# Staging two pairs of batches through a three-part kernel (mixture of experts, linear attention, windowed layers), one core of Trainium2

## The edit

Each engine gets a list of its own, so that a stage can stand in another place on each. Routing, the scatter, the lists of expert tiles and the gather are made once for each pair (23 tiles each, 46 in all), in DRAM tensors of their own; pair 1's normalisation and routing lie beside pair 0's first attention, and pair 0's gather and combination beside pair 1's. The causal attention handles both batches of a pair in one VectorE instruction, with the data laid out so that the summed index is innermost. In the layers the tile number is (l, pair, t, batch of the pair): pair 0 starts while pair 1 is still gathered, and the nets of one pair lie beside the other pair's tiles. The second linear attention of pair 0 starts at the layers' first step, that of pair 1 lies at their end; the nets' norm is spread over two steps; the nets' bias b2 becomes a row of w2, against a row of ones in the hidden tile. The squares in the second attention, and half of the shifted copy, move from GpSimd to ScalarE. The load order at the start is changed, and the tables are made later. The rest of the diff (names, memory places, semaphores) follows from this. Of the list of stages, which is written anew, only the lines after are shown.

```diff
+PAIR_TILES = 2 * TOKENS + E - 1
+SLOT_TILES = PAIRS * PAIR_TILES
 MOE_SLOTS = 4
 PACK = 2 * FF + 2 + FC
-ITEMS = T * 4 * U
+ITEMS = T * 4
...
 def tile_number(b, l, t):
-    return (l * T + t) * B + b
+    return ((l * PAIRS + b // U) * T + t) * U + b % U
 def tile_of(k):
-    return k % B, k // TILES, k // B % T
+    return k // (U * T) % PAIRS * U + k % U, k // TILES, k // U % T
...
 def make_plan():
-    plan, at = [], [0]
+    plan, at = {engine: [] for engine in STEPS}, [0]
+    def put(name, *rest, on=tuple(STEPS)):
+        for engine in on:
+            plan[engine].append((name,) + rest)
...
+    def qkvg(k, **on):
+        put("qkvg", k, **on)
+        if k % T == T - 1:
+            put("gate_tanh", k // T, **on)
+    def items(p, after):
         for i in range(ITEMS + 1):
             if i < ITEMS:
+                if i % 4 == 1 and i > 4:
+                    put("from_state", (p, i // 4))
+                put("from_tile", p * ITEMS + i)
             if i:
+                put("summed", p * ITEMS + i - 1)
+                if i % 4 == 0:
+                    put("attended", (p, i // 4 - 1))
+            after(i)
+    def beside_first(i):
+        for b in second:
+            if i == b:
+                put("norm_xn", b)
+                put("norm_xhat", b)
+            if i == b + 1:
+                put("xn_T", b)
+                put("xhat_T", b)
+            if i == b + 3:
+                put("logits", b)
+            if i == b + 4:
+                put("residual", b - U)
+        if i == 8:
+            put("choose", 1)
+        if i == 9:
+            put("route", 1)
+        if 10 <= i < 14:
+            put("scatter", 1, i - 10)
+        experts(i < ITEMS)
+    def beside_second(i):
+        if i in (0, 2, 4, 6):
+            put("gather", i // 4, i // 2 % 2)
+        if i in (1, 3):
+            put("residual", U + i // 2)
+        for b in first:
+            if i == 4 * b + 6:
+                put("combine", b)
+                put("norm1_stats", b)
+            if i == 4 * b + 7:
+                put("norm1_power", b)
+            if i == 4 * b + 8:
+                put("norm1", b)
+                put("l1_bias", b)
+            if i == 4 * b + 10:
+                put("state_T", b, 0)
+        experts(i % 2 and i < ITEMS)
+    first, second = range(U), range(U, B)
+    for b in first:
+        put("norm_x", b)
+    for b in first:
+        put("norm_xn", b)
+        put("norm_xhat", b)
+    for b in second:
+        put("norm_x", b)
+    put("consts", 0)
+    for b in first:
+        put("xn_T", b)
+        put("xhat_T", b)
+    for b in first:
+        put("logits", b)
+    put("choose", 0)
+    put("route", 0)
+    for k in range(4):
+        qkvg(k, on=("PE",))
+    for k in range(4):
+        qkvg(k, on=("ACT", "DVE"))
+    for c in range(4):
+        put("scatter", 0, c)
+    for k in range(4, U * T):
+        qkvg(k)
+    put("gates", 0)
+    for name in ("gating", "elu"):
+        for b in first:
+            put(name, b)
+    for b in first:
+        put("q_T", b)
+        put("states", b)
+        put("gates_T", b)
+        experts(1)
+    items(0, beside_first)
+    for name in ("att_T", "project0"):
+        for b in first:
+            put(name, b)
+            experts(1)
+    put("tables", 0)
+    for k in range(U * T, B * T):
+        qkvg(k)
+        experts(k % 2)
+    put("gates", 1)
+    experts(2)
+    for name in ("gating", "elu"):
+        for b in second:
+            put(name, b)
+            experts(1)
+    for b in second:
+        put("q_T", b)
+        put("states", b)
+        put("gates_T", b)
+        experts(1)
+    items(1, beside_second)
+    for name in ("att_T", "project0"):
+        for b in second:
+            put(name, b)
+            experts(1)
+    put("layers", 0)
+    beside = {}
+    def at_step(s, where, *stage):
+        beside.setdefault((s, where), []).append(stage)
+    def linear(p, s, pace, where):
+        at_step(s, where, "l1_start", p)
+        for j, name in enumerate(LINEAR):
             for u in range(U):
+                at_step(s + (j + u) // pace, where, name, p * U + u)
+    linear(0, 0, 2, "early")
+    for b in second:
+        u = b - U
+        for c in range(2):
+            at_step(2 * u + c + 1, "late", "gather", b, c)
+        at_step(2 * u + 3, "late", "combine", b)
+        at_step(2 * u + 3, "late", "norm1_stats", b)
+        at_step(2 * u + 4, "late", "norm1_power", b)
+        at_step(2 * u + 5, "early", "norm1", b)
+        at_step(2 * u + 5, "late", "state_T", b, 0)
+    for l in range(L):
+        for p in range(PAIRS):
+            for u in range(U):
+                s = tile_number(p * U + u, l, T - 1) + LAST
+                at_step(s + 1, "early", "shift", p * U + u, l)
+                at_step(s + 1, "late", "norm_stats", p * U + u, l)
+                at_step(s + 2, "early", "norm_power", p * U + u, l)
+                at_step(s + 2, "mid", "norm_h", p * U + u, l)
+                at_step(s + 2, "late", "normed_T", p * U + u, l)
+            for u in range(U):
+                for j in range(3):
+                    at_step(s + 3, "late", "hidden", p * U + u, l, j)
+                at_step(s + 4, "early", "ffn_out", p * U + u, l)
+                if l + 1 < L:
+                    at_step(s + 4, "late", "state_T", p * U + u, l + 1)
+                else:
+                    at_step(s + 4, "late", "final", p * U + u)
+    for b in second:
+        at_step(L * TILES + b - U, "late", "l1_bias", b)
+    at_step(U * T, "late", "hid_ones", 0)
+    linear(1, L * TILES + 1, 2, "late")
+    for s in range(L * TILES + LAST + 4):
+        experts(1)
+        for engine, operations in STEPS.items():
+            for name, behind in operations + (("late", 0),):
+                if name in ("early", "mid", "late"):
+                    plan[engine].extend(beside.get((s, name), ()))
+                elif 0 <= s - behind < L * TILES:
+                    plan[engine].append((name,) + tile_of(s - behind))
+    assert sum(stage[0] == "final" for stage in plan["SP"]) == B and sum(stage[0] == "moe_Y" for stage in plan["PE"]) == SLOT_TILES
     return plan
...
+            def load_x(b):
+                sp.dma_start(x[:, b], xv[:, b]).then_inc(x_loaded[b], 16)
+            load_x(0)
...
+                sp.dma_start(w2[LAST_N:LAST_N + 1, l, 2], A["L1_ffn_b2"][l:l + 1]).then_inc(layers_loaded, 16)
...
-            return i // ITEMS, i % ITEMS // (4 * U), i // U % 4, i % U
-        def kv_cols(u, t, h0, h1):
+            return i // ITEMS, i % ITEMS // 4, i % 4
...
-                def scatter():
-                    pool.wait_ge(zeros_stored, 16)
-                    pool.wait_ge(slots_ready, 1)
-                    for n in range(TOKENS):
-                        for c in range(2):
-                            g.indirect_dma_start(slot_rows[:], bass.IndirectOffsetOnAxis(ap=slot[:, c, n:n + 1], axis=0),
-                                                 tiles(xhat, n // T, n % T), None).then_inc(scattered, 16)
...
+                def scatter(p, c):
+                    if c == 0:
+                        pool.wait_ge(zeros_stored, 16 * PAIRS)
+                        pool.wait_ge(xhat_ready, U * (p + 1))
+                        pool.wait_ge(slots_ready, p + 1)
+                    for n in range(p * TOKENS + c * U, p * TOKENS + (c + 1) * U):
+                        for i in range(2):
+                            g.indirect_dma_start(slot_rows[p][:], bass.IndirectOffsetOnAxis(ap=slot[:, i, n:n + 1], axis=0),
+                                                 tiles(xhat, n // T, n % T), None).then_inc(scattered[p], 16)
+                def gather(b, c):
+                    if b % U == 0 and c == 0:
                         for i in range(MOE_SLOTS):
-                            pool.wait_ge(y_stored[i], 16 * ((SLOT_TILES - 1 - i) // MOE_SLOTS + 1))
-                    if b >= 2:
+                            pool.wait_ge(y_stored[i], 16 * (((b // U + 1) * PAIR_TILES - 1 - i) // MOE_SLOTS + 1))
+                    if b >= 2 and c == 0:
                         pool.wait_ge(combined, b - 1)
-                    for c in range(2):
-                        for t in range(T):
-                            g.indirect_dma_start(got[:, b % 2, (c * T + t) * P:(c * T + t + 1) * P], None, out_rows[:],
-                                                 bass.IndirectOffsetOnAxis(ap=slot[:, c, b * T + t:b * T + t + 1], axis=0)).then_inc(gathered[b], 16)
...
-                        l = rest[0]
-                        f, s = fb(l, i), i % 2
-                        pool.wait_ge(y_updated, tile_number(i, l, T - 1) + 1)
-                        if f >= 2:
-                            pool.wait_ge(hnT_done, f - 1)
-                        hs = hn[:, s].rearrange("p (t d) -> p t d", t=T)
-                        g.tensor_copy(hs[:, :, 0:P // 2], xn[:, i, :, 0:P // 2]).then_inc(h_first, 1)
-                        pool.wait_ge(h_shifted, f + 1)
```

(100 more changed lines are left out.)

637 lines of the change are left out of this document (357 added, 280 removed).

## What the kernel has to compute

```python
# first attention, 16 heads of 8, x is (4, 512, 128)
qkv = norm(x) @ w_qkv;  gate = sigmoid(x @ w_gate);  gate /= mean(gate)      # x: normalised once, or twice for the experts
q, k = elu(q * gate) + 1, elu(k * gate) + 1
out = sum_d q * cumsum(k v) / (sum_d q * cumsum(k) + 1e-5);  out = out @ w_proj + b_proj
# mixture of experts
w, idx = top_k(x @ router_W, 2);  w = softmax(w)
y = sum over the two experts of w * (gelu(norm(x) @ W1[e] + b1) @ W2[e] + b2 + x)
# second attention: no cumulative sum
q', k' = exp(q R - |q|^2 / 2), exp(k R - |k|^2 / 2);  out = q' (k'^T v) / sum(q') @ Wo^T + bo
# two layers: 8 heads of 64, windows of 64 tokens that also see the window before
for l in range(2):
    q, k, v = shift(x) @ wqkv;  q, k = rotary(l2norm(q), l2norm(k))
    x = x + softmax(q k^T in the band) v @ wo
    a, g = norm(shift(x)) @ w1 + b1;  x = x + (a * gelu(g)) @ w2 + b2
```

## Baseline

| what | us |
|---|---|
| median of 3 runs | 861.89 (856.77 to 868.35) |
| the profiled execution, own time | 858.31 |
| its span in the trace | 856.5 |
| PE (TensorE matmul) busy | 605.6 (71%) |
| PEld (weight load) busy | 440.8 (51%) |
| DVE (VectorE) busy | 489.0 (57%) |
| POOL (GpSimd) busy | 418.3 (49%) |
| ACT (ScalarE) busy | 347.2 (41%) |

### Its profile

How to read it: one execution, slowest core, us unless ns; L and a number is a source line. 1 busy time by engine, 2 the same in 40 slices (tenths; PEclk the granted TensorE clock), 3 DMA queues, 4 the chain that set the end, 5 groups by cost and what they waited for, 6 DMA issues and landing times.

```text
span 856.5 us, 13402 instructions
## 1 busy us (share of the span) xinstructions
PE 605.6 (71%) x4976; PEld 440.8 (51%) x4976; DVE 489.0 (57%) x1041; ACT 347.2 (41%) x606; POOL 418.3 (49%) x295
## 2 busy tenths in 40 slices
PE   1540568967978600158898989986667899998676
PEld 0430437857767600025566666674334567776443
DVE  5683495271873012544585578864444688887443
ACT  0201014448433400134565545752334667775321
POOL 3157820004300077566674768842333699996210
PEclk9975778999998865588999999999998999999999
DMA  9511303555644311000011011100000011110000
GB/s 276 164 59 49 102 0 95 138 170 165 176 122 126 100 46 40 19 13 6 8 27 26 14 26 26 27 14 1 6 7 6 21 27 39 26 39 14 1 23 28
DMA packets 37174, 48.67 MB, mean 57 GB/s; under 512 B 4675, under 2 KB 26358, under 8 KB 37110
## 3 DMA queue, kind: packets, MB, share of 16 engines
q1 hardware_dynamic: 35062, 43.61, 18.5%
q0 software_dynamic: 2048, 4.20, 1.7%
HBM read 32.08 MB, written 8.26 MB: 47 GB/s over the span
## 4 chain that ended last, share of the span: by engine, by line
PE 53%; DVE 18%; POOL 12%; issue 7%; ACT 6%; DMA 4%; SPq 1%; DVEq 0%; POOLq 0%; ACTq 0%
PE ps L1300 10%; PE ps L1457 6%; POOL slot_rows L647 4%; POOL arena L658 4%; PE ps L1497 3%; PE ps L1426 3%; PE ps L1434 3%; PE ps L1545 3%; PE ps L1694 3%; DMA arena<-slot_rows 3%; PE ps L1525 3%; PE ps L1463 2%; PE ps L1683 2%; DVE arena L1047 2%; PE ps L1684 2%
## 5 line engine op out<-in xcount | busy, mean ns | idle before, releaser
L1300 PE MATMUL ps<-cst,arena 128*128 128x128 f32 x775 | 119.7, 286 | 67.1 <-DMA arena<-slot_rows 17.9
L1300 PEld LDWEIGHTS ps<-cst,arena 128*128 128x128 f32 x775 | 90.2, 145 | 103.2 <-issue 23.2
L675 POOL TENSOR_TENSOR rn<-ssq,cst 128x16 f32<-128x16 f32 x32 | 96.7, 3023 | 17.9 <-DVE ssq L1155 16.2
L669 POOL TENSOR_TENSOR arena<-arena,tabs 128x512 f32<-128x512 f32 x64 | 94.3, 1493 | 18.6 <-ACT arena L775 18.4
L682 POOL TENSOR_TENSOR arena<-arena,rn 128x1024 f32<-128x1024 f32 x32 | 72.6, 2269 | 42.7 <-DVE arena L1146 38.7
L1137 DVE TENSOR_TENSOR arena<-arena,tabs 128x1024 f32<-128x1024 f32 x32 | 44.3, 1383 | 54.3 <-ACT arena L775 54.3
L1300 PE MATMUL ps<-cst,xn 128*128 128x128 f32 x48 | 11.4, 382 | 87.9 <-DVE xn L935 84.8
L1457 PE MATMUL ps<-wqkv,arena 128*128 128x512 f32 x128 | 64.3, 627 | 7.1 <-ACT arena L766 3.3
L775 ACT ACTIVATE arena<-ps 128x1024 f32<-128x1024 f32 x32 | 32.8, 1025 | 69.5 <-PE ps L1457 69.5
L639 POOL TENSOR_TENSOR arena<-arena 128x1152 f32<-128x1152 f32 x16 | 35.2, 2218 | 52.2 <-DVE arena L1022 27.7
L1300 PEld LDWEIGHTS ps<-cst,xn 128*128 128x128 f32 x48 | 7.7, 193 | 90.1 <-DVE xn L935 68.7
(11 more groups left out here) (189 smaller groups left out, 1361.4 us busy)
## 6 DMA issues: line engine op xcount, KB each, us to landing
arena<-in_pack SPq DMA_DIRECT2D x39, 515.0 KB, 3.8
arena<-arena SPq DMA_DIRECT2D x56, 130.0 KB, 2.3
slot_rows<-arena SPq DMA_DIRECT2D x1, 2496.0 KB, 10.7
arena<-slot_rows SPq DMA_DIRECT2D x39, 64.0 KB, 3.6
out_rows<-arena SPq DMA_DIRECT2D x39, 64.0 KB, 3.3
wqkv<-in_L_ffn_wqkv SPq DMA_DIRECT2D x1, 1536.0 KB
x<-in_x SPq DMA_DIRECT2D x2, 512.0 KB, 7.8
out<-x SPq DMA_DIRECT2D x4, 256.0 KB, 2.3
```

The lines of the kernel that those rows point to most:

```text
L669: last = g.tensor_tensor(o[:, :, :, a:a + HD], q[:, :, :, c:c + HD], bc(tabs[:, l, 1, t, :, a:a + HD], 2, H1), ALU.mult)
L675: g.tensor_tensor(rn[:, b % 2], ssq[:, b % 2], mhalf, ALU.pow).then_inc(rn_ready, 1)
L1300: return nc.tensor.transpose(dst, src, ident)
```

## Expected

The bound was taken to change by stretch: GpSimd's scatter at the front, mostly PE in experts and steady layers. 862 - 25 - 75 - 42 = 720 us, put at 725 for in-order waits, between 685 and 772.

## Measured

The edit saved 16.2% of the run time.

The changed kernel takes 721.08 us (median of 4 runs, 717.58 to 725.51), the kernel before beside it 860.01 us (856.77 to 868.35). The ratio is 0.8375, with a 95% interval of 0.8289 to 0.8461. All ratios here leave out executions over 1.5% above the fastest of their kernel, which count as slow; the medians do not. The profiled execution has a span of 723.7 us at a mean granted clock of 0.95 (0.904 before).

The account below looks back on a forecast made before the run.

Parts of the forecast that it names:

- Gather, combination and norm: From 290 to 375 us, PE working 17 of 85 us: moved beside other work, about 10 us stay, -75 us.
- the experts' stretch: From 92 to 290 us: 177 us of PE at a share of 0.9 gives 197 us, so no change.
- The earlier start of the experts: Experts start at pair 0's first causal item, VectorE has half as many items: PE's share rises from 0.81 to 0.9.
- Seven more expert tiles cost 17 us of TensorE: Two lists of expert tiles cost seven tiles more, first product 1.2 us a tile, second much the same: about +17 us.
- The front: From 44 to 92 us, before the first attention: half the scatter issues and two batches' normalisation less ahead, -25 us.
- The 20 us for the scatter: Half of GpSimd's 32 scatter issues no longer stand before pair 0's attention; with gaps between issues, 20 us off.
- The layers: 481.5 us with PE busy 404: gap between layers filled, PE at 0.92 of the time, 439 us, -42 us.
- half of the 71.5 us tail gone: At the end of the layers: about half of the 71.5 us tail goes, part of the layers' -42 us.
- some of it back: At the end of the layers: the second pair's linear attention gives back some of the gain; no separate size given.
- The strongest way to the other side: In-order waits stall tiles: 12 us a step instead of 7.6, 32 steps give back 140 us, 865 us; slower: chance 0.02.

## Review

### Why the prediction was right, and where it missed

The prediction said 725 us, and the kernel took 721.1 us against 860.0 before. **The main cause of the gain is that TensorE, which was idle for 251 of 856.5 us, is idle for 121 of 723.7 us, with the same busy time (605.6 and 603.2 us) although seven more expert tiles are in it; most of this is order of work.** With four placements put back together (routing of both pairs first, experts late, all gathers ahead of the layers, a gap between the layers) the kernel took 808.1 us: 87 of the 139 us come back, and 70 of the 85 us between the profiled spans are idle time of TensorE. About 24 us more are visible in the traces ahead of the first scatter, where the kernel now loads x first, makes its tables later and routes pair 0 before it normalises pair 1; what they bring at the end was not tested by itself. The rest, some 28 us by the medians, stays without a test of its own; the pair order inside the layers and the paired causal instructions (47.7 instead of 70.9 us of VectorE) are candidates, not shown.

- *Gather, combination and norm, 85 us with TensorE almost idle, go off the path and about 10 us stay: -75 us. In the experts' stretch seven more tiles and an earlier start balance: no change.* The sum over both is right: from the first causal product to the layers it was 270.8 us and is 196.5, -74.3 us. The split was wrong. With all gathers put back behind the last expert tile the time rose by 43.5 us, to 764.6, and not by 75: far more than 10 us stay. In that run the last causal product came 13.5 us earlier and the layers up to the last projection took 17.3 us less, so about 31 us are still paid where the gathers, combinations and norms now stand. The earlier start of the experts was put too low. By the prediction's own shares it is 177 / 0.81 less 177 / 0.9, an estimate of 22 us; with the experts started only at the ninth causal item the time rose by 32.5 us, to 753.6.
- *Seven more expert tiles cost 17 us of TensorE.* Both products of the experts took 102.7 us for 46 tiles, 2.23 us a tile, so 15.6 us for seven: right. TensorE's busy time did not grow by them, and the prediction had no term for that. With the four placements back it was 618.5 us for the same work, at a mean granted clock of 0.904 instead of 0.95.
- *The front: half of the scatter's issues and two batches' norm less, -25 us.* The first causal product came 41.7 us earlier. But an early start is worth less at the end: with both pairs routed and scattered first, it came 20.1 us later, the layers began only 2.4 us later, and the time rose by 8.4 us, which is hardly more than the runs differ. The 20 us for the scatter were over-valued, and a term was missing that the profile before could have shown: loads and tables ahead of the first norm, 9 us, and the other pair's norm ahead of the routing.
- *The layers, 439 instead of 481.5 us, -42 us, with half of the 71.5 us tail gone.* This is the step that missed by most in the sum by stretch. From the first projection to the end it was 488.2 us and is 471.4, -16.8 us. The tail from the last projection on did not shrink, it grew from 85.4 to 92.2 us, because pair 1's second linear attention stands in it: with that left out the kernel took 698.4 us, 22.7 us less, and the tail 66.3 us. The prediction had put this down as "some of it back". TensorE is busy 0.87 of the layers' time, not 0.92. With no tiles started beside pair 1's nets between the layers the time rose by 17.2 us only, since even in that gap TensorE was busy 52 of 62 us.
- *The strongest way to the other side, in-order lists that stall every tile behind a net's wait, to 12 us a step.* It did not come: from the first to the last projection the 32 tiles with all that stands beside them took 379.2 us, 11.9 us a tile (402.8 us and 12.6 before, by the same marks), but that time is work: 335.4 us of it TensorE's.

The two misses, 17 us too little gain from the front and 25 us too much from the layers, nearly cancelled. In the stretch between them, 31 us too much for the gathers was hidden by other terms: 10 us too little for the experts' start, and seven tiles that did not lengthen TensorE's busy time. That the total came within 4 us is in part luck.

The clock moved too. With all gathers put back behind the last expert tile, TensorE worked 1.1 of the 44.6 us of their issues at a granted clock of 0.50, which is 1.2 GHz. This agrees with the Trainium skill, page "TensorE: Matmul & The Clock Gate", Part 1, by which the half rate is the default state and activity releases the full one. From the kernel before to the changed one the mean clock went from 0.904 to 0.95. The experts' first product took 299 ns a matmul in the kernel before, and 284 ns in the changed one.

The Trainium skill, page "Perfetto Trace Analysis", section Optimization Strategy, says that a kernel whose most contended engine changes over time may gain when these regimes are interleaved. The runs here agree: 32.5 us for the experts beside a causal stage in which VectorE is busy 34 of 39.8 us when it stands alone, 43.5 us for the gathers on GpSimd with their combination and norm, and only 17.2 us where both sides of the overlap were TensorE's.

### What to carry to other kernels

Price an overlap by what the bounding engine does in both stages. Work of one engine laid into another engine's stage brought 32.5 and 43.5 us here, while tiles laid beside nets, both TensorE's, brought 17.2 us; these are three cases of different length, and no rule is shown by them. A stage that waits for a whole list can go early only in parts for which the list is split. With the gathers placed just ahead of the layers, a list for each pair still let the first 16 of 32 issues go beside pair 1's attention, and that alone was worth 21 of the 43.5 us. What is moved beside other work is still paid in part, 31 us here. Look where the moved work lands at the end: a tail that was to halve grew, because one stage had been put behind everything.

### What the runs showed of the hardware

- An indirect transfer issued by GpSimd mostly took 0.94 to 1.04 us of the engine (single ones up to 1.9 us), with 0.30 us before the next, whether it gathered or scattered, so about 1.26 us for a row block of 64 KB, and a gather's data landed 2.5 to 2.7 us after issue (medians). The 32 scatters in a row of the kernel before took 42 us.
- GpSimd's power of 128x16 elements took 2.90 us, longer than its product of 128x1024 elements, 1.90 us (medians; the means are 2.96 and 2.14 us in the changed kernel).
- One VectorE product over both batches took 754 ns where two took 451 ns each, 16% less. The sum over the innermost index took 742 ns for both where two took 656 ns each, 43% less; there the layout changed too (the summed index was strided and is now contiguous), and which of the two did it was not tried.
